# Transposes of gathered rows placed in the middle of the gate/up products of a mixture-of-experts block

### Which function is being tuned?

```python
x = x + xattn(layernorm(x), ctx, mask)
# for every row of layernorm(x), top 2 of 8 experts by x @ router.T
gate = einsum('bsd,efd->bsef', xn, w_gate)
up = einsum('bsd,efd->bsef', xn, w_up)
hidden = silu(gate) * up
x = x + einsum('bsef,edf,bse->bsd', hidden, w_down, weights)
```

### Which lines change?

The four transposes of the gathered rows of block b+2 move from behind the down products into the gate/up products, behind the two transposes of the hidden rows, ahead of the products of the third of the four steps over the features. Their waits move with them. On ScalarE, the eviction of these transposes moves ahead of the eviction of y.

```diff
+            def turn_gathered(r, u):
+
+                b = STEPS * r + u
+                v = u + 2
+                pe.wait_ge(gathered[v % 2], 8 * STEPS * r + 16 * (v // 2 + 1))
+                if has(r, u, 0):
+                    pe.wait_ge(g_lo, b + 1)
+                    pe.wait_ge(g_hi, b + 1)
+                for k in range(KD):
+                    mm = t.transpose(ps_xg[:, v % 2, k, :], xg[:, v % 2, k * P:(k + 1) * P], ident[:, :])
+                mm.then_inc(g_turned, 1)
+
...
                     if k == KD // 2 and has(r, u, -1):
 
                         turn_hidden(r, u)
+                    if k == KD // 2 and has(r, u, 2):
+                        turn_gathered(r, u)
                     for w in (w_hi, w_lo):
...
                     mm.then_inc(down, 1)
-                if has(r, u, 2):
-
-                    v = u + 2
-                    pe.wait_ge(gathered[v % 2], 8 * STEPS * r + 16 * (v // 2 + 1))
-                    if has(r, u, 0):
-                        pe.wait_ge(g_lo, b + 1)
-                        pe.wait_ge(g_hi, b + 1)
-                    for k in range(KD):
-                        mm = t.transpose(ps_xg[:, v % 2, k, :], xg[:, v % 2, k * P:(k + 1) * P], ident[:, :])
-                    mm.then_inc(g_turned, 1)
...
+                if has(r, u, 2):
+
+                    v = u + 2
+                    act.wait_ge(g_turned, b + 3)
+                    if has(r, u, 0):
+                        act.wait_ge(gate_up, b + 1)
+                    s.activation(xg_hi[:, v % 2, :, :], ps_xg[:, v % 2, :, :], ACT.Copy).then_inc(g_hi, 1)
                 if has(r, u, -1):
                     v = u - 1
                     act.wait_ge(down, b)
...
-                if has(r, u, 2):
-
-                    v = u + 2
-                    act.wait_ge(g_turned, b + 3)
-                    if has(r, u, 0):
-                        act.wait_ge(gate_up, b + 1)
-                    s.activation(xg_hi[:, v % 2, :, :], ps_xg[:, v % 2, :, :], ACT.Copy).then_inc(g_hi, 1)
```

### Where does the old version spend its time?

How to read it: one execution, slowest core, us unless ns; L and a number is a source line. 1 busy time by engine, 2 the same in 40 slices (tenths; PEclk the granted TensorE clock), 3 DMA queues, 4 the chain that set the end, 5 groups by cost and what they waited for, 6 DMA issues and landing times.

```text
span 318.3 us, 5949 instructions
## 1 busy us (share of the span) xinstructions
PE 257.9 (81%) x1429; PEld 203.4 (64%) x1430; DVE 181.5 (57%) x449; ACT 143.0 (45%) x352; POOL 174.0 (55%) x203
## 2 busy tenths in 40 slices
PE   0887788778878504479999999999999999999940
PEld 0755466456555401268888888888888888888820
DVE  4999999999988789923433333333333333333310
ACT  1784664565464137023444444444444434444420
POOL 6586665566465038233475565666465556656231
PEclk9999999999999655569999999999999999999985
DMA  5986776676521690043676776667667575766533
GB/s 196 376 264 233 258 229 214 227 231 210 206 103 69 234 359 1 7 128 72 122 130 106 136 132 115 124 126 132 112 119 132 108 132 123 132 110 121 68 45 54
DMA packets 24242, 47.68 MB, mean 150 GB/s; under 512 B 3040, under 2 KB 4064, under 8 KB 24224
## 3 DMA queue, kind: packets, MB, share of 16 engines
q0 software_dynamic: 8736, 20.45, 35.6%
q1 hardware_dynamic: 15488, 27.02, 24.8%
HBM read 28.33 MB, written 19.14 MB: 149 GB/s over the span
## 4 chain that ended last, share of the span: by engine, by line
PE 57%; DVE 21%; issue 7%; DMA 5%; ACT 5%; POOL 2%; POOLq 1%; SPq 1%; DVEq 0%; ACTq 0%
PE ps_gu L666 17%; PE ps_y L696 15%; PE ps_gu L672 8%; PE ps_xg L706 7%; DVE xn L895 6%; PE ps_s L559 4%; DVE hot_row L992 3%; DMA out<-y,slot_token 3%; DVE bn_b L842 3%; DVE x L823 2%; PE ps_h L648 2%; ACT xn_t L745 2%; DMA router_w<-router_t 1%; DVE xn L870 1%; ACT ctx_t L743 1%
## 5 line engine op out<-in xcount | busy, mean ns | idle before, releaser
L534 POOL DMA_INDIRECT out<-y,slot_token x39 | 61.8, 1585 | 32.6 <-SPq L407 25.0
L529 POOL DMA_INDIRECT xg<-xn_rows,slot_token x39 | 38.5, 987 | 54.6 <-PE ps_xg L706 47.3
L1048 DVE TENSOR_TENSOR xg_lo<-ps_xg,xg_hi 128x512 fp32r<-128x512 f32 x39 | 27.0, 692 | 69.9 <-ACT xg_hi L803 69.9
L666 PE MATMUL ps_gu<-w_hi,xg_hi 128*128 x156 | 59.8, 383 | 0.0
L666 PE MATMUL ps_gu<-w_lo,xg_hi 128*128 x156 | 53.0, 340 | 0.0
L795 ACT ACTIVATE y<-ps_y,gate_slot 128x512 f32<-128x512 f32 x39 | 26.8, 688 | 44.9 <-PE ps_y L696 43.6
L460 POOL TENSOR_TENSOR w_lo<-w_stage,w_hi 128x512 fp32r<-128x512 f32 (+1 forms) x32 | 41.3, 1292 | 6.5 <-ACT w_hi L726 6.2
L672 PE MATMUL ps_gu<-w_hi,xg_lo 128*128 x156 | 33.8, 339 | 0.0
L1038 DVE TENSOR_TENSOR hid<-act_g,ps_gu 128x128 f32<-128x128 f32 x39 | 11.3, 289 | 36.8 <-ACT act_g L788 36.8
L788 ACT ACTIVATE act_g<-ps_gu 128x192 f32<-128x192 f32 x39 | 12.9, 330 | 41.2 <-PE ps_gu L672 41.2
L706 PE MATMUL ps_xg<-ident,xg 128*128 128x128 f32 x156 | 26.4, 294 | 5.4 <-DMA xg<-xn_rows,slot_token 5.4
(11 more groups left out here) (149 smaller groups left out, 508.9 us busy)
## 6 DMA issues: line engine op xcount, KB each, us to landing
w_stage<-weights SPq DMA_DIRECT2D x32, 256.0 KB, 3.2
xn_rows<-xn SPq DMA_DIRECT2D x17, 256.0 KB, 2.2
x<-x SPq DMA_DIRECT2D x16, 256.0 KB, 2.9
ctx_in<-ctx SPq DMA_DIRECT2D x16, 256.0 KB, 3.2
out<-x SPq DMA_DIRECT2D x4, 1024.0 KB, 8.2
rest_stage<-rest_weights SPq DMA_DIRECT2D x16, 64.0 KB, 2.5
xg<-xn_rows,slot_token POOLq DMA_INDIRECT x39, 3.4
out<-y,slot_token POOLq DMA_INDIRECT x39, 4.8
```

What stands on the lines that cost most here:

```text
L529: g.indirect_dma_start(out=xg[:, (b + 3) % 2, :], out_offset=None, in_=xn2_rows[:, :], in_offset=bass.IndirectOffsetOnAxis(ap=slot_token[: ...
L534: g.indirect_dma_start(out=out[:, :], out_offset=bass.IndirectOffsetOnAxis(ap=slot_token[:, b - 2:b - 1], axis=0), in_=y[:, b % 2, :], in_ ...
L666: t.matmul(ps_gu[:, u % 2, 0:2 * F], xg_hi[:, u % 2, k, :], w[:, bass.ds(e * WGU + k * 2 * F, 2 * F)], start=(k == 0 and w is w_hi), stop= ...
L1048: v_.tensor_tensor(xg_lo[:, v % 2, :, :], ps_xg[:, v % 2, :, :], xg_hi[:, v % 2, :, :].bitcast(F32), ALU.subtract).then_inc(g_lo, 1)
```

### How fast was the old version?

| | |
|---|---|
| median of three runs | 320.55 us (320.52 to 321.0) |
| profiled execution, its own time | 320.07 us |
| its span | 318.3 us |
| TensorE (matmul) busy | 257.9 us, 81% |
| TensorE busy from 165 to 296 us of the span | all of it |
| granted TensorE clock from 165 to 296 us | 1.00 of full |
| granted TensorE clock from 133 to 149 us | 0.77 |
| gather of a block, issue to landing, median | 3.4 us |
| scatter of a block, issue to landing, median | 4.8 us |

### Did it help?

New time over old: 1.0128, so slower.

Fourteen runs of the changed kernel on the chips used here had a median of 325.04 us (324.59 to 326.96); fourteen runs of the kernel before had 321.25 us (319.63 to 325.19). The ratio is 1.0128, 95% interval 1.0102 to 1.0155, which is +4.1 us (3.3 to 5.0). Ratios and intervals compare only executions in the same, faster state of the chip, so a ratio can differ a little from the quotient of the two medians. The range of the prediction ended at 323.9 us. The two profiled executions, 320.07 and 324.94 us, are 4.87 us apart.

What follows compares the result with a forecast made beforehand. TensorE was taken to set the pace of the block stage, 4.28 us a block, with no work removed. The sum was 320.55 + 0.9 (head) + 0.4 (tail) + 37 x 0.01 = about 322.2 us, range 321.1 to 323.9.

Steps and rivals of the forecast that it cites:

- One more set of transposes ahead of each block's down products: At the tail, the last down products stand behind one more set of four transposes: +0.41 us, once.
- The four transposes cost 0.10 us each in the middle too: In steady blocks, the moved transposes cost the same among the gate/up products: no gain, perhaps 0.01 to 0.03 us lost.
- The forecast's way to a faster kernel: Six transposes in one run cost 0.05 us a block less and the gather lands in time: 319.1 us; faster, chance 0.07.
- TensorE waits for the gather of block 2: At the head, rows land near 141.56, needed at 140.42: about 1.1 us wait, some 0.2 won back, +0.9 us.

### Why was the prediction wrong?

The forecast was 322.2 us with a range of 321.1 to 323.9: slower by about 1.7 us. The direction held. The size did not: the change costs 4.1 us (3.3 to 5.0), and the changed kernel's median is 325.04 us. (The kernel before had 320.55 us when the forecast was made and 321.25 us in the fourteen runs; that is 0.7 us of the miss.) **The main cause is two losses of about the same size: every steady step is 0.05 us longer, 1.84 us in all, and the move in the first step alone costs about 2.2 us, of which 1.2 us are two waits of TensorE, 0.79 for a gather and 0.40 for hidden rows.** With the move made in the first step alone, and everything else as before, the kernel was slower by 2.2 us (1.1 to 3.2). With the move made in every step but the first, it was slower by 1.5 us (0.3 to 2.7).

**One more set of transposes ahead of each block's down products, +0.41 us.** This held. In a kernel with the first step as before, with four transposes in the middle of every later step, and with an early rise of the clock, the first down product came 12.22 us behind the first gather instead of 11.79, +0.43 us. The tail, from the eviction of the y on which the end hangs to the last instruction, kept its 22.3 us.

**The four transposes cost 0.10 us each in the middle too, so a steady block loses some 0.01 us.** This step failed; the term was mis-sized by five. The step went from 4.274 to 4.325 us, both in the changed kernel and in the kernel with the move in every step but the first: 1.84 us over 35 steps, where 0.37 us stood in the sum. The forecast took the cost of four transposes, 0.41 us, from a step with and a step without them at the old place, directly behind the last down product, which has 64 rows. That cost belongs to the place. These rows of the kernel before show the old place and the two hidden transposes in the middle:

```profile
239.96 0.49 PE L696 MATMUL ps_y<-w_rest,hid_lo 64*128 x1
240.38 0.66 PE L706 MATMUL ps_xg<-ident,xg 128*128 128x128 f32 x4
240.79 0.42 PE L666 MATMUL ps_gu<-w_hi,xg_hi 128*128 x1
241.05 0.34 PE L666 MATMUL ps_gu<-w_lo,xg_hi 128*128 x1
...
241.58 0.38 PE L648 MATMUL ps_h<-ident,hid 128*128 128x128 f32 x2
241.72 0.42 PE L666 MATMUL ps_gu<-w_hi,xg_hi 128*128 x1
241.98 0.34 PE L666 MATMUL ps_gu<-w_lo,xg_hi 128*128 x1
```

And these of the changed kernel show the same two places:

```profile
244.13 0.49 PE L710 MATMUL ps_y<-w_rest,hid_lo 64*128 x1
244.55 0.44 PE L680 MATMUL ps_gu<-w_hi,xg_hi 128*128 x1
244.83 0.34 PE L680 MATMUL ps_gu<-w_lo,xg_hi 128*128 x1
...
245.36 0.38 PE L660 MATMUL ps_h<-ident,hid 128*128 128x128 f32 x2
245.58 0.60 PE L648 MATMUL ps_xg<-ident,xg 128*128 128x128 f32 x4
245.93 0.42 PE L680 MATMUL ps_gu<-w_hi,xg_hi 128*128 x1
246.20 0.34 PE L680 MATMUL ps_gu<-w_lo,xg_hi 128*128 x1
```

At the old place, four transposes and a product spanned 240.38 to 241.05, 0.67 us; without the transposes the product alone spans 244.55 to 244.83, 0.28 us (it costs 0.175 us in a stream of products). So 0.39 us are saved there. In the middle, two transposes and a product spanned 241.58 to 241.98, 0.40 us; with the four they span 245.36 to 246.20, 0.84 us. So 0.44 us are paid there: 0.05 us a step more than is saved.

The chip showed that the place behind the 64-row product is the cause, and not a run of six transposes in itself. With all six transposes at that place the step was 4.28 us again, and with the two hidden ones there and the four in the middle it was 4.288 us. Both of these kernels kept the new order on ScalarE, so that isn't the cause either. The forecast's way to a faster kernel, six transposes in one run at 0.05 us a block less, showed in neither place. What differs behind the 64-row product is probably a weight load that nothing hides: the load of the product there starts together with it, both at 244.55 us. A load ahead of a transpose takes 142 ns and one ahead of a gate/up product 189 ns (medians of the kernel before), and 0.05 us is their difference. That last link is argued, not isolated.

**TensorE waits for the gather of block 2, +0.9 us in all.** The wait was there, 0.79 us where 1.1 was reckoned. But this step failed too, as the term left out two costs behind the wait. One is a second wait: the hidden transposes of block 0 now find only four products between them and the end of block 0's gate/up products, where four transposes stood as well, and wait 0.40 us for ScalarE and VectorE. The other is the clock. The block stage begins at a granted clock of 0.50 (1.2 GHz), at which four transposes last 1.12 us instead of 0.60 and a product takes 0.32 us instead of 0.175. In the trace of the kernel before the clock rose 1.2 us behind the first product, in that of the changed kernel 5.8 us behind it. With the move made in the first step alone it rose 3.9 us behind it, and the first down product came 2.09 us later than before: 0.79 and 0.40 us are the waits, which leaves 0.9 us for the longer stretch of low clock. The Trainium skill, page "TensorE: Matmul & The Clock Gate", section "What's actually happening", says that throttled is the default and that activity releases the throttle, from a moment that shifts from run to run. The traces agree with the shifting: with no pause at all the rise came 1.1, 1.2, 3.6, 4.0 and 4.3 us behind the first product.

**What stays open.** Whether the pause itself puts the rise off. The three traces with a pause had it after 3.9, 5.8 and 8.0 us, later on the whole than the five without, but 3.9 lies among those. With four added matmuls in the pause, the first down product came 14.62 us behind the first gather, between the 13.2 us expected if the clock rises as before and the 15.5 us expected if it doesn't react, and the time was +3.3 us with an interval of 0.3 to 6.3. So the share of the pause in the clock's cost isn't settled. The profiled execution of the kernel before, with its early rise, is 1.2 us below the median of its fourteen runs and that of the changed kernel at its median, so an early rise may be why the profiles lie 4.9 us apart and the timed runs 4.1 us. The parts add up within their errors: 0.4 + 1.8 + 2.2 = 4.4 us, and the two timed kernels with one part of the move each, 2.2 + 1.5 = 3.7 us.

### What carries over to other kernels?

A block at the end of a pipeline that lacks an instruction tells what that instruction costs at its place, and not what it costs elsewhere: also measure what its neighbours cost once it is gone, and look at the same kind of instruction at the new place. Before moving work earlier inside a step, check the first steps of the pipeline apart, since a gather with slack in every steady step may have none in the first. In this kernel a wait of 0.8 us in the first step went with a loss of 2.2 us, and the moment at which the clock rose there differed from trace to trace by more than the wait; so one profile of such a stretch isn't enough.

### What did the runs show of the hardware?

- In kernels that didn't pause, the granted clock rose anywhere from 1.1 to 4.3 us behind the first product of the stage, with TensorE busy all the time between. In two kernels with the same work up to the first down product, it came 12.22 us behind the first gather with the rise after 1.1 us and 13.47 us with the rise after 4.3 us, so the moment of the rise is worth about 1.3 us.
- The transposes follow the clock as the products do: four of 128x128 f32 lasted 1.12 us at a granted clock of 0.50 and 0.60 us at 1.00.
- In one kernel TensorE stood still for 1.8 us in the middle of the steady stretch, with the clock at 1.00 until then. The clock fell about 0.9 us after it went on, products took 0.32 us each for about 3 us, and that one step took 7.62 us instead of 4.28.
- The weight loads of 128x128 f32 ahead of a transpose took 142 ns, those ahead of a product 189 ns. Among the other products the next load starts while a product runs; behind the 64-row product it starts together with its own matmul, and there the step was 0.05 us shorter with a transpose next than with a product next. That the difference of the loads makes this 0.05 us is argued, not isolated.
